# Half of a symmetric similarity matrix by transposes instead of matmuls, in a fused conv, attention and expert kernel

## The chip, the cores and the metric

The kernel runs on one core of a Trainium2 chip. The metric is the device time of one execution in microseconds (us), median of three runs. The core has a matrix engine (TensorE, "PE"; its weight loads are listed apart as "PEld"), a vector engine (DVE), a scalar engine (ACT), a GpSimd engine (POOL) and a queue engine that starts the transfers (SP).

## The reference

The input is 32 images of 128 channels by 32 x 32 pixels, all float32. For each image:

```python
x = x + conv3x3(group_norm(x)) + bias            # layer 0
t = tokens(x)                                    # 1024 tokens of 128 channels
u = layer_norm(t)
xn = u / norm(u)
sim = softmax(xn @ xn.T / 0.5, axis=-1)          # 1024 x 1024
sim = sim + softmax(sim, axis=-2)
y = u - 0.1 * (sim @ u)
t = t + layer_norm(y) * w + b
z = layer_norm(t)
t = t + top2_of_8_experts(z)                     # router, 8 dense experts, gated
```

The matrix `xn @ xn.T` is symmetric, and so is its exponential before the division by the row sums.

## The kernel before

**Tiling.** An image is 1024 tokens, cut into T = 8 tiles of 128 (`t`, `k`) or 2 halves of 512 (`h`). There are 32 images; several are in work at once, each at another stage.

**Stages of an image.** Group norm (`group_*`, `gn_round`, `low_gn`); the convolution as 27 float32r matmuls for each half (`conv`, called in three parts of nine), which all go to the one bank `ps_conv`; its result is added to the input by `conv_out`, transposed to tokens by `misc_x1` and copied by `x1_copy`. Then the first layer norm: `first_stats`, `first_norms` on DVE, `first_scales` on POOL, `normalise` on ACT, and `misc_xn` transposes the unit tokens back, which `xn_round` and `low_xn` split in a high and a low float32r part, `xnhi` and `xnlo`.

**Similarity.** For each token tile t, `sim` makes 128 rows of the similarity in `ps_sim` (two banks, one buffer): for each half three float32r matmuls of 128 x 128 weights and 512 columns, high by high, high by low and low by high. `exp_sim` on ACT takes exp of the 1024 columns into `es[:, t, :]` and sums each row into `rsum`. `sim` of the next tile waits for that. `es` has one buffer, so `exp_sim` of tile t also waits until `scale_rows` has read tile t of the image before. When all eight tiles are there, `inverse_sums` takes the reciprocals, `misc_rinv` and `rinv_copy` spread them over the partitions, and for each k come `scale_rows` (DVE), `exp_s` (ACT), `both_softmaxes` (DVE) and `attend` (PE, float32).

**The rest.** `attention_residual`, two more layer norms (`second_*`, `residual_norm`, `third_*`), `misc_z`, the router (`misc_router`, `logits`, `two_largest`, `gates`), the gates' transposes `misc_gates` with two ACT copies for each half (`gate_copy`, `gate_parts`). SP writes the gate rows to memory (`store_gates`) and reads each back over all partitions (`spread_gates`, 512 KB each, ring of three). `gate_tokens` multiplies on DVE, `expert` is two float32 products for each expert, `expert_bias` and `add_t1` add into the same `ps_ffn`, `out_copy` and `store` end the image.

**Order.** Each engine has its own queue and works strictly in the order that is written out by hand in the `run` function of its block; this is called once for each step, with images named from `past3` to `next4` by their distance. What belongs to one image thus lies in several steps, and the distances on one engine needn't be those on another. All waits are on semaphores. `ps_misc` is one bank that all the small transposes share; `reader` is the semaphore of whoever must have read it before the next may write.

Of the kernel before, what the change touches and what calls it, by code (L numbers as in the profile page):

```python
# [56 lines left out]
def build(nc, x, conv_w, conv_b, ln_w, ln_b, router_w, router_b, expert_w, expert_b,  # L57
# [13 lines left out]
    with ExitStack() as ctx:  # L71
# [60 lines left out]
        rsum = [sb(f"rsum_{p}", [P, T]) for p in range(2)]  # L132
        rinv = sb("rinv", [P, T])
# [123 lines left out]
        s_outc = sem("s_outc")  # L257
        s_stored = [sem(f"s_stored{h}") for h in range(NH)]
# [45 lines left out]
        def _(sp):  # L304
# [10 lines left out]
            def run(it):  # L315
                next4, past2, past3 = (it.image(d) for d in (4, -2, -3))
# [23 lines left out]
                if past3:  # L340
                    spread_gates(past3, 6)
                    spread_gates(past3, 7)
                if past2:
                    store_gates(past2)
                    spread_gates(past2, 0)
                    spread_gates(past2, 1)
                    spread_gates(past2, 2)
                    spread_gates(past2, 3)
                    spread_gates(past2, 4)
                if next4:  # L350
                    load(next4)
                if past3:
                    store(past3)
                if past2:
                    spread_gates(past2, 5)
# [6 lines left out]
        def _(pe):  # L362
# [5 lines left out]
            def run(it):  # L368
                next3, next2, next1, now, past1, past2, past3 = (it.image(d) for d in (3, 2, 1, 0, -1, -2, -3))


                if next2:
                    reader = (s_gve, next2.n + 1)
                elif past2:
                    reader = (s_lg, past2.n + 1)
                elif next1:
                    reader = (s_xnlo, NH * next1.n + 2)
                elif now:
                    reader = (s_rb, NH * now.n + 2)
                elif past3:  # L380
                    reader = (s_gt, 2 * NH * past3.n + 4)
# [123 lines left out]
                if past2:  # L505
                    misc_gates(past2, 0)
                if next1:
                    sim(next1, 4)
                if past3:
                    expert(past3, 6)  # L510
                if past2:
                    misc_gates(past2, 1)
                if past3:
                    expert(past3, 7)
                if next2:
                    conv(next2, 0, 18, 27)
                if next1:
                    sim(next1, 5)
                if now:
                    attend(now, 3)  # L520
                if next2:
                    conv(next2, 1, 0, 9)
                if next1:
                    sim(next1, 6)
                if past1:
                    misc_z(past1, 0)
                if next2:
                    conv(next2, 1, 9, 18)
                if past1:
                    misc_z(past1, 1)  # L530
                if next2:
                    conv(next2, 1, 18, 27)
                    misc_x1(next2, 0)
                if next1:
                    sim(next1, 7)
                if next2:
                    misc_x1(next2, 1)
                if past2:
                    expert(past2, 0)
                if now:  # L540
                    attend(now, 4)
                if next1:
                    misc_rinv(next1, 0)
                if now:
                    attend(now, 5)
                if next1:
                    misc_rinv(next1, 1)
                if now:
                    attend(now, 6)
                if past2:  # L550
                    expert_bias(past2)
                if now:
                    attend(now, 7)
                if past2:
                    expert(past2, 1)
                if next2:
                    misc_xn(next2, 0)
                if past2:
                    add_t1(past2, 0)
                    expert(past2, 2)  # L560
                if next2:
                    misc_xn(next2, 1)
                if past2:
                    add_t1(past2, 1)
                    expert(past2, 3)
                if past1:
                    misc_router(past1)
                if past2:
                    expert(past2, 4)
                if next2:  # L570
                    sim(next2, 0)
                if next3:
                    misc_gmean(next3)
# [4 lines left out]
                if next2:  # L578
                    sim(next2, 1)
                if next1:  # L580
                    attend(next1, 1)
                if next2:
                    sim(next2, 2)
                if next1:
                    attend(next1, 2)
                if next3:
                    conv(next3, 0, 0, 9)
                if next2:
                    sim(next2, 3)
                if next3:  # L590
                    conv(next3, 0, 9, 18)
                if past2:
                    expert(past2, 5)
# [4 lines left out]
        def _(act):  # L598
# [4 lines left out]
            def run(it):  # L603
                next3, next2, next1, now, past1, past2 = (it.image(d) for d in (3, 2, 1, 0, -1, -2))
# [84 lines left out]
                if next1:  # L689
                    exp_s(next1, 0)  # L690
                if next2:
                    xn_round(next2, 1)
                if next1:
                    exp_s(next1, 1)
                    exp_s(next1, 2)
                if next2:
                    exp_sim(next2, 0)
                    exp_sim(next2, 1)
                if next3:
                    gn_round(next3)  # L700
                if next2:
                    exp_sim(next2, 2)
                if next1:
                    exp_s(next1, 3)
                if past1:
                    gate_exp(past1)
                if next2:
                    exp_sim(next2, 3)
                if next1:
                    exp_s(next1, 4)  # L710
                if past1:
                    gate_copy(past1, 0)
                    gate_parts(past1, 0)
                    gate_copy(past1, 1)
                    gate_parts(past1, 1)
                if next2:
                    exp_sim(next2, 4)
                    unit_tokens(next2)
                if past2:
                    out_copy(past2, 0)  # L720
                if next2:
                    exp_sim(next2, 5)
                if next1:
                    exp_s(next1, 5)
                if past2:
                    out_copy(past2, 1)
# [4 lines left out]
                if next2:  # L731
                    exp_sim(next2, 6)
                if next1:
                    exp_s(next1, 6)
                    exp_s(next1, 7)
# [5 lines left out]
                if next2:  # L741
                    exp_sim(next2, 7)
                    rinv_copy(next2, 0)
                    rinv_copy(next2, 1)
                if next3:
                    normalise(next3, 0)
                    normalise(next3, 1)
                    xn_round(next3, 0)
            iterations(act, NB, run)
# [3 lines left out]
        def _(pool):  # L753
# [3 lines left out]
            G.memset(gnlo[:].bitcast(F32), 0.0).then_inc(s_gnpad, 1)  # L757
            pool.wait_ge(s_nhalf, 1)
            pool.wait_ge(s_const, 16 * CONST_LOADS)

            def run(it):
                next1, now, past1, past2, past3 = (it.image(d) for d in (1, 0, -1, -2, -3))
# [46 lines left out]
                if past3:  # L809
                    third_scale(past3)  # L810
                if now:
                    first_scales(now)
                if past1:
                    residual_bias(past1)
                if next1:
                    group_scale(next1)
                if past2:
                    second_scale(past2)
# [4 lines left out]
        def _(dve):  # L823
# [16 lines left out]
                                   op0=ALU.mult, op1=ALU.add).then_inc(s_wsplit, 3)  # L840

            def run(it):
# [187 lines left out]
                if past3:  # L1030
                    gate_tokens(past3, 5)
                if past1:
                    second_stats(past1, 0)
                if past2:
                    logits(past2)
                if now:
                    both_softmaxes(now, 1)
                if next2:
                    group_variance(next2)
                if now:  # L1040
                    scale_rows(now, 3)
# [126 lines left out]
```

## Time and profile before

| what | value |
|---|---|
| median of 3 runs | 2109.62 us (2108.24 to 2113.11) |
| profiled execution, its own time | 2111.65 us |
| its span, first to last instruction | 2109.5 us |
| mean granted TensorE clock | 0.977 |
| PE busy, share of the span | 95% |
| DVE | 82% |
| ACT | 53% |
| POOL | 19% |

Busy times of PE are modelled: a matmul's record reaches to the end of its way through the array, and the next begins before that. What a matmul holds the engine for is read from the distance between the starts of neighbours in the timeline. DVE and ACT records overlap their neighbours a little too.

### The profile page before, as it was taken

The page shows a single profiled execution, that of the slowest core. Times are in us where ns is not written, and L with a number is a line of the kernel's source. Part 1 is how long each engine was busy: PE and PEld are TensorE (multiplying, and loading weights), DVE is VectorE, ACT ScalarE, POOL GpSimd, SP SyncE. Part 2 cuts the span into 40 slices and gives each one's busy share as a digit, 9 for nine tenths or more (in the row PEclk, how much of TensorE's full clock was granted, in tenths as well). Part 3 has the DMA queues.
Part 4 walks back from the last instruction along what each step waited for, and adds up shares of the span by engine and source line. Part 5 has one row for each costly group of instructions (what it writes and reads, how often), then busy time and mean ns, then how long its engine had stood idle before and what let it go on. Part 6 is the DMA issues. An engine that isn't in the chain of part 4 may idle for free. (4 is left out here: it accounts for less than half of the span.)

```text
span 2109.5 us, 35088 instructions
## 1 busy us (share of the span) xinstructions
PE 1996.2 (95%) x10624; PEld 1517.7 (72%) x10624; DVE 1722.2 (82%) x5062; ACT 1121.4 (53%) x2305; POOL 398.1 (19%) x327
## 2 busy tenths in 40 slices
PE   3688999999999999999999999999999999999877
PEld 2577777777777777777777777777777777777543
DVE  2267888888889888889888888988888898888874
ACT  1456565555555555555655556565555556555430
POOL 1112212222120222212021212212121211222110
PEclk9799999999999999999999999999999999999988
DMA  1000222222322122222211232222122222212234
GB/s 58 11 11 11 81 81 71 69 93 101 101 91 84 67 68 92 100 101 90 80 71 64 96 100 100 91 80 72 61 100 100 93 91 83 76 52 90 91 112 169
DMA packets 52837, 171.59 MB, mean 81 GB/s; under 512 B 6608, under 2 KB 7144, under 8 KB 52712
## 3 DMA queue, kind: packets, MB, share of 16 engines
q1 hardware_dynamic: 52712, 170.30, 23.8%
q14 instruction: 93, 0.76, 0.1%
q8 instruction: 32, 0.52, 0.1%
HBM read 152.45 MB, written 17.83 MB: 81 GB/s over the span
## 5 line engine op out<-in xcount | busy, mean ns | idle before, releaser
L413 PEld LDWEIGHTS ps_att<-u,s 128*128 128x128 f32 x4096 | 489.9, 193 | 36.6 <-issue 25.6
L413 PE MATMUL ps_att<-u,s 128*128 128x128 f32 x4096 | 507.0, 277 | 1.5 <-DVE s L939 1.5
L422 PE MATMUL ps_ffn<-zg,ew 128*128 128x512 f32 x1024 | 494.6, 607 | 9.0 <-DVE zg L1028 8.9
L609 ACT ACTIVATE es<-ps_sim 128x1024 f32<-128x1024 f32 x256 | 261.4, 1021 | 303.0 <-PE ps_sim L391 302.8
L1028 DVE TENSOR_TENSOR zg<-zT,gb 128x1024 f32<-128x1024 f32 x256 | 309.3, 1219 | 84.9 <-DMA gb<-gate_rows 64.8
L615 ACT ACTIVATE fx<-s 128x1024 f32<-128x1024 f32 x256 | 269.1, 1052 | 136.6 <-DVE s L932 134.6
L932 DVE TENSOR_TENSOR s<-es,rbc 128x1024 f32<-128x1024 f32 x256 | 311.4, 1228 | 34.0 <-ACT rbc L621 31.8
L939 DVE SCALAR_TENSOR_TENSOR s<-fx,ci,s 128x1024 f32<-128x1024 f32 x256 | 328.9, 1285 | 9.1
L422 PEld LDWEIGHTS ps_ffn<-zg,ew 128*128 128x128 f32 x1024 | 183.1, 194 | 147.5 <-issue 129.8
L401 PE MATMUL ps_conv<-gnhi,cwhi 128*128 128x512 f32 x576 | 255.9, 444 | 6.8 <-DVE gnlo L891 5.7
L401 PE MATMUL ps_conv<-gnlo,cwhi 128*128 128x512 f32 x576 | 235.2, 408 | 0.0
L401 PE MATMUL ps_conv<-gnhi,cwlo 128*128 128x512 f32 x576 | 234.9, 408 | 0.0
L389 PE MATMUL ps_sim<-xnhi 128*128 128x512 f32 x512 | 227.6, 445 | 6.5 <-DVE xnlo L921 4.5
L391 PE MATMUL ps_sim<-xnhi,xnlo 128*128 128x512 f32 x512 | 204.7, 400 | 0.0
L390 PE MATMUL ps_sim<-xnlo,xnhi 128*128 128x512 f32 x512 | 203.2, 397 | 0.0
L674 ACT ACTIVATE xnt<-x1t,l1nbn,l1a 128x128 f32<-128x128 f32 x256 | 102.0, 480 | 125.1 <-POOL l1nbn L784 125.1
L765 POOL TENSOR_TENSOR l1rs<-l1ve,nhalf 128x8 f32<-128x8 f32 x32 | 52.4, 1637 | 568.0 <-DVE l1ve L907 568.0
L765 POOL TENSOR_TENSOR l3rs<-l3ve,nhalf 128x8 f32<-128x8 f32 x32 | 52.4, 1636 | 507.4 <-DVE l3nm L978 507.4
L401 PEld LDWEIGHTS ps_conv<-gnhi,cwhi 128*128 128x128 f32 x576 | 110.3, 191 | 36.8 <-issue 8.2
L401 PEld LDWEIGHTS ps_conv<-gnhi,cwlo 128*128 128x128 f32 x576 | 110.1, 191 | 31.0
L401 PEld LDWEIGHTS ps_conv<-gnlo,cwhi 128*128 128x128 f32 x576 | 110.4, 192 | 29.2 <-issue 6.5
L389 PEld LDWEIGHTS ps_sim<-xnhi 128*128 128x128 f32 x512 | 98.4, 192 | 33.7 <-issue 11.2
(103 smaller groups left out, 2619.3 us busy)
## 6 DMA issues: line engine op xcount, KB each, us to landing
gb<-gate_rows SPq DMA_DIRECT2D x256, 512.0 KB, 3.8
xc<-x SPq DMA_DIRECT2D x32, 512.0 KB, 4.7
out<-outc SPq DMA_DIRECT2D x64, 256.0 KB, 4.8
gate_rows<-grow SPq DMA_DIRECT2D x32, 32.0 KB
es<-conv_w SPq DMA_DIRECT2D x1, 576.0 KB
ew<-expert_w SPq DMA_DIRECT2D x1, 512.0 KB
ident<-identity SPq DMA_DIRECT2D x1, 64.0 KB
gmat<-group_mean SPq DMA_DIRECT2D x1, 64.0 KB
```

What stands on the lines that cost most here:

```text
L389: mm(half(ps_sim, h), tile(hi, t), half(hi, h), start=True, stop=False)
L390: mm(half(ps_sim, h), tile(hi, t), half(lo, h), start=False, stop=False)
L391: m = mm(half(ps_sim, h), tile(lo, t), half(hi, h), start=False, stop=True)
L401: m = mm(rows(ps_conv[:]), wts[:, tap, :], padded(src, h, tap // KS, tap % KS), start=(n == 0), stop=(n == TAPS * PARTS - 1))
L413: m = mm(tile(ps_att, t), tile(s1[k % RING], t), u[g.par][:, k, :], start=(k == 0 and t % TPH == 0), stop=(k == T - 1), skip_group_check=True)
L422: m = mm(half(ps_ffn, h), ew[:, e, :], half(zg[e % ZG_RING], h), start=(e == 0), stop=(e == E - 1), skip_group_check=True)
L609: A.activation(es[:, t, :], ps_sim[:], ACT.Exp, scale=INV_TEMP, accum_out=rsum[g.par][:, t:t + 1]).then_inc(s_e_tile, 1)
L615: A.activation(fx[k % 2][:], s1[k % RING][:], ACT.Exp, accum_out=csum[g.par][:, k:k + 1]).then_inc(s_f_tile, 1)
L765: return G.tensor_tensor(dst, src, nhalf[:].to_broadcast([P, src.shape[1]]), ALU.pow)
L932: V.tensor_tensor(s1[k % RING][:], es[:, k, :], rbc[:], ALU.mult).then_inc(s_s_tile, 1)
L939: V.scalar_tensor_tensor(out=s1[k % RING][:], in0=fx[k % 2][:], scalar=ci[g.par][:, k:k + 1], in1=s1[k % RING][:], op0=ALU.mult, op1=ALU.a ...
L1028: V.tensor_tensor(zg[e % ZG_RING][:], zT[g.par][:], gb[e % GB_RING][:], ALU.mult).then_inc(s_zg, 1)
```

## The change

`sim` of tile t makes only the blocks from the diagonal on by matmul: columns from t*128 to 1024, so the half that holds the diagonal has 512, 384, 256 or 128 columns, and for t of 4 and more the first half has none. The t blocks left of the diagonal are PE transposes of blocks of exp that are already in `es`. `exp_sim` copies these to `es[:, t, :]` with an Identity activation that also sums them into a new `rlow`, and takes exp of the rest, summed into `rsum`. `inverse_sums` adds the two sums first. `rlow` is zeroed once by POOL.

The orders of PE, ACT, POOL, DVE and SP are rewritten. The border of a step lies elsewhere, so the distances in the names shift; beside that, work changes place within the step. The functions called are the same, each once for each image and index. The diff is cut to its core:

```diff
                 def sim(g, t):
                     pe.wait_ge(s_xnlo, NH * g.n + NH)
                     pe.wait_ge(s_e_tile, T * g.n + t)
                     hi, lo = xnhi[g.par], xnlo[g.par]
-                    for h in range(NH):
-                        mm(half(ps_sim, h), tile(hi, t), half(hi, h), start=True, stop=False)
-                        mm(half(ps_sim, h), tile(hi, t), half(lo, h), start=False, stop=False)
-                        m = mm(half(ps_sim, h), tile(lo, t), half(hi, h), start=False, stop=True)
+                    for j in range(t):
+                        nc.tensor.transpose(tile(ps_sim, j), tile(es[:, j, :], t), ident[:])
+                    for h in range(t // TPH, NH):
+                        a, b = max(t * P, h * HALF), (h + 1) * HALF
+                        mm(ps_sim[:, a:b], tile(hi, t), hi[:, a:b], start=True, stop=False)
+                        mm(ps_sim[:, a:b], tile(hi, t), lo[:, a:b], start=False, stop=False)
+                        m = mm(ps_sim[:, a:b], tile(lo, t), hi[:, a:b], start=False, stop=True)
                     m.then_inc(s_sim_ps, 1)
...
                 def exp_sim(g, t):
...
-                    A.activation(es[:, t, :], ps_sim[:], ACT.Exp, scale=INV_TEMP,
+                    at = t * P
+                    if t:
+                        A.activation(es[:, t, 0:at], ps_sim[:, 0:at], ACT.Identity,
+                                     accum_out=rlow[g.par][:, t:t + 1])
+                    A.activation(es[:, t, at:HW], ps_sim[:, at:HW], ACT.Exp, scale=INV_TEMP,
                                  accum_out=rsum[g.par][:, t:t + 1]).then_inc(s_e_tile, 1)
...
                 def inverse_sums(g):
...
-                    V.reciprocal(rinv[:], rsum[g.par][:]).then_inc(s_rinv, 1)
+                    V.tensor_tensor(rtot[:], rsum[g.par][:], rlow[g.par][:], ALU.add).then_inc(s_rtot, 1)
+                    dve.wait_ge(s_rtot, g.n + 1)
+                    V.reciprocal(rinv[:], rtot[:]).then_inc(s_rinv, 1)
...
+            for p in range(2):
+                G.memset(rlow[p][:], 0.0).then_inc(s_nhalf, 1)
...
+            dve.wait_ge(s_nhalf, 3)
```

The new orders, one line for an engine's stretch (the image's distance in brackets):

```
PE    xn0[n2] attend7[now] add_t1_0[p2] xn1[n2] add_t1_1 expert2[p2] router[p1] sim0[n2] expert3 gmean[n3]
      attend0[n1] gvar sim1 expert4 attend1 sim2 bias[p2] expert5 conv_h0_a[n3] gates0[p1] sim3 expert6
      conv_h0_b gates1 conv_h0_c sim4 expert7 attend2 conv_h1_a sim5 z0[now] conv_h1_b z1 conv_h1_c x1_0[n3]
      attend3 x1_1 sim6 expert0[p1] sim7 attend4 expert1[p1] rinv0[n2] attend5 rinv1 attend6
ACT   exp_s3[n1] exp_sim3[n2] gate_copy1[p1] unit_tokens[n2] gate_parts1[p1] exp_s4 out_copy0[p2] exp_sim4
      z_tokens0,1[now] z_copy0 exp_sim5 out_copy1 exp_s5 z_copy1 x1_copy0,1[n3] exp_sim6,7 exp_s6,7 rinv_copy0[n2]
      normalise0[n3] rinv_copy1 normalise1 xn_round0 exp_s0[n2] xn_round1 exp_s1 exp_sim0,1[n3] gn_round[n4]
      gate_exp[now] exp_s2 exp_sim2 gate_parts0[now] gate_copy0
DVE   ... both_softmaxes3,4[now] gate_tokens0,1,2[p2] both_softmaxes5 conv_out1[n2] first_stats0[n2]
      scale_rows7 first_stats1 first_norms[n2] group_stats_done[n3] gate_tokens3 group_aggregate inverse_sums[n1]
      both_softmaxes6,7 gate_tokens4 scale_rows0[n1] low_xn0[n2] scale_rows1 attention_residual0[now] low_xn1 ...
POOL  group_scale[n3] second_scale[now] residual_bias[n2] third_scale[now] first_scales[n3]
SP    spread5[p2] load[n4] spread6,7[p2] store[p3] store_gates[p1] spread0,1,2,3,4[p1]
```

Before, two parts of conv and three groups of four transposes lay between `sim(6)` and `sim(7)` on PE; ACT ran `gate_copy` and `gate_parts` of both halves one right after the other; DVE had `gate_tokens(2)` and `group_stats` between `first_stats(1)` and `first_norms`, and other products between `gate_tokens` 0, 1 and 2.

## Rows read from the trace of the kernel before

**Rows 1.** The page's part 1: busy time, share of the span, instructions of each engine.

```profile
PE 1996.2 (95%) x10624; PEld 1517.7 (72%) x10624; DVE 1722.2 (82%) x5062; ACT 1121.4 (53%) x2305; POOL 398.1 (19%) x327
```

**Rows 2.** Windows: length, busy time of each engine, PEclk, DMA share, GB/s.

```profile
122.00:305.00 183.00, 169.37 (x943) 139.04 (x942) 143.04 (x426) 107.52 (x222) 36.77 (x30) 0.95 0.13 44
305.00:1939.00 1634.00, 1620.99 (x8832) 1241.78 (x8831) 1420.01 (x4174) 925.59 (x1907) 332.35 (x266) 1.00 0.25 86
1939.00:2109.50 170.50, 133.86 (x564) 80.47 (x562) 119.10 (x366) 52.53 (x110) 14.61 (x10) 0.89 0.33 115
...
1000.00:1061.00 61.00, 60.77 (x333) 46.66 (x332) 53.50 (x158) 34.96 (x72) 12.37 (x11) 1.00 0.25 86
...
1038.00:1040.00 2.00, 2.00 (x17) 1.85 (x17) 0.64 (x1) 2.00 (x5) 0.98 (x2) 1.00 0.99 379
```

**Rows 3.** Timeline of PE in one period: start, us, instruction, count, idle before.

```profile
1001.85 0.66 PE L442 MATMUL ps_misc<-ident,xnt 128*128 128x128 f32 x4 [0.21 <-ACT xnt L674]
...
1005.58 1.88 PE L422 MATMUL ps_ffn<-zg,ew 128*128 128x512 f32 x4
1007.30 1.85 PE L464 MATMUL ps_misc<-rw,zT 128*128 128x8 f32 x16
...
1014.34 0.48 PE L389 MATMUL ps_sim<-xnhi 128*128 128x512 f32 x1
...
1015.79 1.95 PE L413 MATMUL ps_att<-u,s 128*128 128x128 f32 x16
...
1022.94 0.39 PE L389 MATMUL ps_sim<-xnhi 128*128 128x512 f32 x1
...
1024.30 0.40 PE L401 MATMUL ps_conv<-gnhi,cwhi 128*128 128x512 f32 x1
...
1037.48 1.95 PE L413 MATMUL ps_att<-u,s 128*128 128x128 f32 x16
1039.18 0.48 PE L401 MATMUL ps_conv<-gnhi,cwhi 128*128 128x512 f32 x1
...
1042.84 0.60 PE L442 MATMUL ps_misc<-ident,yv 128*128 128x128 f32 x4
1043.19 0.49 PE L401 MATMUL ps_conv<-gnhi,cwhi 128*128 128x512 f32 x1
1043.52 0.40 PE L401 MATMUL ps_conv<-gnlo,cwhi 128*128 128x512 f32 x1
1043.76 0.40 PE L401 MATMUL ps_conv<-gnhi,cwlo 128*128 128x512 f32 x1
...
1049.91 0.60 PE L442 MATMUL ps_misc<-ident,x1c 128*128 128x128 f32 x4
...
1062.88 0.66 PE L442 MATMUL ps_misc<-ident,xnt 128*128 128x128 f32 x4
```

**Rows 4.** Groups by line: busy us, mean ns of one, idle before.

```profile
L609 ACT ACTIVATE es<-ps_sim 128x1024 f32<-128x1024 f32 x256 | 261.4, 1021 | 303.0 <-PE ps_sim L391 302.8 <-DVE s L932 0.3
...
L609 ACT ACTIVATION_READ_ACCUMULATOR es<-ps_sim 128x1 f32 x256 | 49.4, 193 | 0.0
...
L442 PE MATMUL ps_misc<-ident,yv 128*128 128x128 f32 x256 | 40.2, 281 | 13.0 <-ACT yv L681 9.2 <-ACT zT L637 3.9
...
L621 ACT COPY rbc<-ps_misc 128x512 f32<-128x512 f32 x64 | 37.5, 586 | 124.6 <-PE ps_misc L442 124.6
```

**Rows 5.** Timeline of DVE in the same period, between x1 and the first scales.

```profile
1053.01 1.22 DVE L1028 TENSOR_TENSOR zg<-zT,gb 128x1024 f32<-128x1024 f32 x1
...
1055.46 0.17 DVE L907 TENSOR_SCALAR l1ve<-l1mv 128x8 f32<-128x8 f32 x1
```

**Rows 6.** Timeline of SP in the same period: gate rows out, then spread.

```profile
1033.47 0.28 SPq L331 DMA_DIRECT2D gate_rows<-grow  x1
1035.33 11.79 SPq L337 DMA_DIRECT2D gb<-gate_rows  x5
```

**Rows 7.** Timeline of DVE: the first gate product of that image.

```profile
1039.36 1.22 DVE L1028 TENSOR_TENSOR zg<-zT,gb 128x1024 f32<-128x1024 f32 x1 [1.58 <-DMA gb<-gate_rows]
```

More of the change, by code:

```diff
@@ L132, in build @@
         rsum = [sb(f"rsum_{p}", [P, T]) for p in range(2)]
+        rlow = [sb(f"rlow_{p}", [P, T]) for p in range(2)]
+        rtot = sb("rtot", [P, T])
         rinv = sb("rinv", [P, T])
@@ L315, in run @@
             def run(it):
-                next4, past2, past3 = (it.image(d) for d in (4, -2, -3))
+                next4, past1, past2, past3 = (it.image(d) for d in (4, -1, -2, -3))
                 def load(g):
@@ L368, in run @@
             def run(it):
-                next3, next2, next1, now, past1, past2, past3 = (it.image(d) for d in (3, 2, 1, 0, -1, -2, -3))
-                if next2:
-                    reader = (s_gve, next2.n + 1)
-                elif past2:
[L375 to L381, printed above, removed]
+                next3, next2, next1, now, past1, past2 = (it.image(d) for d in (3, 2, 1, 0, -1, -2))
+                if next1:
+                    reader = (s_rb, NH * next1.n + 2)
+                elif next2:
+                    reader = (s_x1t, NH * next2.n + 2)
+                elif past1:
+                    reader = (s_zT, NH * past1.n + 2)
+                elif past2:
+                    reader = (s_gt, 2 * NH * past2.n + 4)
                 else:
@@ L503, in misc_gates @@
                     m.then_inc(s_gt_ps, 1)
[L505 to L514, printed above, removed]
-                if next2:
[L516 to L551, printed above, removed]
+                if next2:
+                    misc_xn(next2, 0)
                 if now:
@@ L579, in run @@
                     sim(next2, 1)
+                if past2:
+                    expert(past2, 4)
                 if next1:
@@ L583, in run @@
                     sim(next2, 2)
+                if past2:
+                    expert_bias(past2)
+                    expert(past2, 5)
+                if next3:
+                    conv(next3, 0, 0, 9)
+                if past1:
+                    misc_gates(past1, 0)
+                if next2:
+                    sim(next2, 3)
+                if past2:
+                    expert(past2, 6)
+                if next3:
+                    conv(next3, 0, 9, 18)
+                if past1:
+                    misc_gates(past1, 1)
+                if next3:
+                    conv(next3, 0, 18, 27)
+                if next2:
+                    sim(next2, 4)
+                if past2:
+                    expert(past2, 7)
                 if next1:
@@ L586, in run @@
                 if next3:
-                    conv(next3, 0, 0, 9)
+                    conv(next3, 1, 0, 9)
                 if next2:
-                    sim(next2, 3)
+                    sim(next2, 5)
+                if now:
+                    misc_z(now, 0)
                 if next3:
-                    conv(next3, 0, 9, 18)
-                if past2:
-                    expert(past2, 5)
+                    conv(next3, 1, 9, 18)
+                if now:
+                    misc_z(now, 1)
+                if next3:
+                    conv(next3, 1, 18, 27)
+                    misc_x1(next3, 0)
+                if next1:
+                    attend(next1, 3)
+                if next3:
+                    misc_x1(next3, 1)
+                if next2:
+                    sim(next2, 6)
+                if past1:
+                    expert(past1, 0)
+                if next2:
+                    sim(next2, 7)
+                if next1:
+                    attend(next1, 4)
+                if past1:
+                    expert(past1, 1)
+                if next2:
+                    misc_rinv(next2, 0)
+                if next1:
+                    attend(next1, 5)
+                if next2:
+                    misc_rinv(next2, 1)
+                if next1:
+                    attend(next1, 6)
             iterations(pe, NB, run)
@@ L603, in run @@
             def run(it):
-                next3, next2, next1, now, past1, past2 = (it.image(d) for d in (3, 2, 1, 0, -1, -2))
+                next4, next3, next2, next1, now, past1, past2 = (it.image(d) for d in (4, 3, 2, 1, 0, -1, -2))
                 def exp_sim(g, t):
@@ L761, in run @@
             def run(it):
-                next1, now, past1, past2, past3 = (it.image(d) for d in (1, 0, -1, -2, -3))
+                next3, next2, now = (it.image(d) for d in (3, 2, 0))
                 def inv_sqrt(dst, src):
@@ L1064, in run @@
                     gate_tokens(past3, 7)
                 if past1:
-                    residual_norm(past1, 1)
+                    third_variance(past1)
+                if now:
+                    both_softmaxes(now, 2)
+                    scale_rows(now, 4)
+                if next2:
+                    conv_out(next2, 0)
+                if next3:
+                    group_stats(next3)
                 if now:
                     scale_rows(now, 5)
-                if past1:
-                    third_stats(past1, 0)
@@ L1071, in run @@
[L1071 removed]
+                    scale_rows(now, 6)
                     both_softmaxes(now, 3)
[L1073 to L1077 removed]
+                    both_softmaxes(now, 4)
                 if past2:
                     gate_tokens(past2, 0)
+                    gate_tokens(past2, 1)
+                    gate_tokens(past2, 2)
                 if now:
[L1081 to L1083 removed]
@@ L1107, in run @@
                 if next1:
+                    inverse_sums(next1)
+                if now:
+                    both_softmaxes(now, 6)
+                    both_softmaxes(now, 7)
+                if past2:
+                    gate_tokens(past2, 4)
+                if next1:
                     scale_rows(next1, 0)
-                if past2:
-                    gate_tokens(past2, 3)
+                if next2:
+                    low_xn(next2, 0)
                 if next1:
```

202 lines of the change are left out of this document (92 added, 110 removed).

## The prediction, made before the run

> **What bounds the kernel now.** I began with the busy shares: PE 95%, DVE 82%, ACT 53% [rows 1]. A share over the whole span mixes stages, so I went to the windows [rows 2]. From 305 to 1939 us PE is busy 1620.99 of 1634 us at a granted clock of 1.00 (2.4 GHz): 13 us idle in some 27 images. In a single period DVE is busy 53.50 of 61 us and ACT 34.96. So the middle is bound by PE, and DVE has 7.5 us to spare for each image. In the last 170.5 us PE is busy 133.86 us; there it isn't the bound.
>
> The next view is PE's timeline, read by the distance between starts [rows 3]. The same block of transposes returns after 1062.88 - 1001.85 = 61.03 us, which is the period. A `sim` between two parts of conv takes 1024.30 - 1022.94 = 1.36 us, so 0.227 for a matmul of 512 columns. One behind a float32 product takes 1.45 (1014.34 to 1015.79), 0.09 more for the change of kind. Three of the eight follow conv and five don't: 3 x 1.36 + 5 x 1.45 = 11.33 us for an image. An attend is 16 instructions of 128 columns, each with its own weights, in 1.70 us (1037.48 to 1039.18): 0.106 each.
>
> **PE, part by part.** The columns of one of the three products fall from 8192 to 4608. Of 48 matmuls 18 stay 512 wide: 18 x 0.227 = 4.09 us. Six each become 384, 256 and 128 wide. No row shows a float32r matmul narrower than 512. In proportion to columns they would take 0.170, 0.114 and 0.057; the nearest row for 128 columns behind 128 fresh weights is attend's 0.106 [rows 3], so I take 0.170, 0.114 and 0.106: 6 x 0.39 = 2.34 us. The lower bound is proportion throughout, 2.05; the upper one, that a narrow matmul holds PE as long as a wide one, 18 x 0.227 = 4.09.
>
> The 28 transposes (0 + 1 + ... + 7) are of the kind that `misc_z` makes. Four of them and the first conv matmul behind take 1043.52 - 1042.84 = 0.68 us; less 0.24 for a conv matmul (1043.52 to 1043.76) that is 0.44, or 0.109 each with the change of kind in it, and by starts alone 0.35 / 4 = 0.088 [rows 3]. I take attend's 0.106, between the two: 28 x 0.106 = 2.97 us, with 0.088 and 0.109 as bounds (2.46 and 3.05). The change of kind costs 0.09 in the six sims that don't follow conv, 0.54, and in the upper bound in all eight, 0.72.
>
> Together 4.09 + 2.34 + 2.97 + 0.54 = 9.94 us against 11.33: 1.39 us less for an image. The bounds are 4.09 + 2.05 + 2.46 + 0.54 = 9.14 (2.19 less) and 4.09 + 4.09 + 3.05 + 0.72 = 11.95 (0.62 more). The transposes thus eat most of what the matmuls give: 44% of the columns go, but only an eighth of the stage's time.
>
> In the groups by line one such transpose is listed with 281 ns [rows 4], which is how long its record lasts, not how long it holds the engine. The Trainium skill (TensorE: Matmul & The Clock Gate, Part 4: PE-mode transpose) gives about 275 ns for one in a kernel's context, and says that transposes don't count as activity for the clock gate. The record agrees with that figure, but the distance between starts does not. Priced at 275 ns the 28 would cost 7.7 us and the change would lose.
>
> **ACT.** Columns stay 1024 for each tile; new is one more instruction and its accumulator read in seven tiles. From 1021 ns for 1024 columns and 586 for 512 [rows 4] the fixed part is 0.15 us, and the read is 0.19: at most 0.34 x 7 = 2.4 us, with records overlapping perhaps 1. ACT has 26 us idle in a period [rows 2], so it is hidden by that. Where this cover could fail is the chain sim, copy, exp, next sim: PE waits in order, and behind a waiting `sim` stand the attends. The tightest place is now `sim(6)`, one expert, `sim(7)`. The expert gives 1.72 us (1005.58 to 1007.30) [rows 3]. The chain needs 0.16 for the last matmul's record beyond its slot (0.39 against 0.23), and 1.02 + 0.15 + 0.19 on ACT: 1.5 us. It just fits; if the accumulator read counts twice, PE waits 0.2 us in each image, which would be 6 us in all.
>
> **DVE, POOL, start.** The addition and its wait cost about 0.3 us of the 7.5 idle. The two memsets and the wait for them lie before the first image, behind the loads of constants: nothing, and below a microsecond if not hidden.
>
> **The orders.** I laid the new PE order end to end with the distances above and looked at who must be ready. From `x1(1)` to `xn(0)` PE has two sims, two experts, three attends and two rinv blocks, about 11.8 us; before it was 1062.88 - 1049.91 = 13.0 and PE waited 0.21 for it [rows 3]. The need falls as well, because the gate product and the group statistics that held up `first_norms` from 1053.01 to 1055.46 are gone [rows 5]: 13.0 - 2.4 = 10.6, which is under 11.8. So nothing is late there. Moved DMAs are the same in number: SP still issues eight spreads, one write of gate rows, one load and two stores for an image. In SP's new order `load` now waits between spreads, and the store stands ahead of `store_gates`; both are of earlier images and ready by then, so I cost SP's order at nothing, covered by the time that the gate write waits for ACT anyway. I take no gain for the 0.21 us waits either, and none for fill and drain.
>
> **The sum.** PE-bound periods: 1634 / 61.03 = 26.8, and of the three in 122 to 305 us, where PE is busy 93% [rows 2], I count 2.2. That is 29 x 1.39 = 40 us. The profiled execution took 2111.65 us (span 2109.5), 2 us above the median of 2109.62; its span and the median are equal for this purpose. 2109.6 - 40 = 2070 us. The bounds of the unknown prices: 29 x 2.19 = 64, so 2046, and 29 x 0.62 = 18 more, so 2128.
>
> **Rivals.** First, narrow matmuls don't shrink. If only the 128-wide ones cost what a float32 product of 128 columns costs, two instructions or 0.212, that adds 6 x 0.106 = 0.64 us, and 29 x 0.75 leaves 2088 (chance 0.12). If all narrow ones cost 0.227 it is the upper bound, 2128, slower (0.06). Nothing in the trace decides this, since all float32r rows are 512 wide.
>
> Second, the order of DVE becomes the bound. Its idle time falls from 7.5 to 61.0 - 1.4 - 53.8 = 5.8 us, and now the three gate products 0, 1, 2 stand in a row, with `both_softmaxes(5)` and `conv_out(1)` behind them, for which `x1(1)` and so all later PE work waits. Their rows come from memory: write issued 1033.47, spreads from 1035.33, first product at 1039.36 after waiting 1.58 [rows 6, 7], so 5.9 us; at 379 GB/s [rows 2] each further 512 KB is 1.4 us, so the third is there after 8.7. ACT's `unit_tokens` moreover stands now before `gate_parts(1)`, which starts the write. By my layout DVE reaches the first product 6.8 us after the write can start, so the wait is near nothing; from 2 us earlier on it decides. It gives back up to 1.4 us an image with 1.4 us of waiting (2110, no change) and ends slower beyond: 3 us more make 2110 + 29 x 1.6 = 2156. I hold it for partly true at most: 2095 to 2125 (0.18: 0.02 faster, 0.07 same, 0.09 slower).
>
> Third, transposes hold PE for their 281 ns: 28 x 0.175 = 4.9 us more, 3.5 above the present, 2211. Against it stand four of them with the change of kind in 0.44. A fallen clock belongs here too: against it stands the granted 1.00 in a stretch with 48 transposes an image already, and the longest new run, seven, is 0.75 us. Both together 0.04. The Trainium skill's sentence on the clock gate (same page and section) would have the clock fall here; this trace doesn't bear it out.
>
> Fourth, everything at its cheap bound and the 13 us idle partly gone: 2046 (0.10). The forecast itself has 0.50, with 2057 to 2083 as its own range.
>
> **How the numbers follow.** What this kernel's measurement can tell from no change is about 0.2%, 4 us. Faster: 0.50 + 0.10 + 0.12 + 0.02 = 0.74; same 0.07; slower 0.06 + 0.09 + 0.04 = 0.19. The range from 2042 to 2115 holds the forecast, the cheap bound, the 0.212 case and about half of the second rival; outside are 2128, 2211 and the rest of it.
>
> **What would show it.** In the timeline: narrow matmuls at 0.17, 0.11 and 0.106 by their starts, transposes at 0.09 to 0.11, `sim(7)` near 1.2 us; a period near 59.6; PE still over 98% busy in the middle at clock 1.00; no wait of `sim(7)` for ACT above 0.2. It would be wrong if the 128-wide ones show 0.2 or more, if DVE's waits for gate transfers grow beyond 2 us an image, or if PE's idle time in the middle is well above 13 us.

## The result, and the profile after

The changed kernel took 2039.17 us (median of 4, 2035.40 to 2039.75) against 2110.55 for the kernel before, a ratio of 0.9657 with a 95% interval of 0.9644 to 0.9669. That is 71 us less where 40 were forecast, and just below the range (2042). The profiled execution took 2035.4 us.

The page's busy times and the windows of the kernel after, to set beside [rows 1, 2]:

```profile
PE 1929.3 (95%) x11136; PEld 1502.6 (74%) x11136; DVE 1729.3 (85%) x5094; ACT 1155.3 (57%) x2753; POOL 415.1 (20%) x329
```

```profile
122.00:305.00 183.00, 171.01 (x1077) 142.59 (x1076) 159.88 (x468) 113.47 (x276) 42.62 (x35) 0.99 0.16 56
305.00:1866.00 1561.00, 1552.79 (x9126) 1218.76 (x9124) 1403.19 (x4149) 943.44 (x2251) 341.19 (x260) 1.00 0.26 88
1866.00:2033.60 167.60, 131.70 (x616) 83.20 (x614) 123.04 (x382) 55.79 (x128) 15.00 (x10) 0.92 0.36 117
```

PE still bounds the middle: it is idle for 8 of 1561 us, at a granted clock of 1.00. DVE has 158 us idle there, 6 for an image. So the new bound is the old one with less work. The timeline of PE after, `sim(5)` behind conv and ahead of z, then the end of `sim(6)`, then `sim(7)`:

```profile
1000.70 0.71 PE L391 MATMUL ps_sim<-ident,es 128*128 128x128 f32 x5
1001.16 0.42 PE L394 MATMUL ps_sim<-xnhi 128*128 128x384 f32 x1
1001.42 0.33 PE L395 MATMUL ps_sim<-xnlo,xnhi 128*128 128x384 f32 x1
1001.59 0.34 PE L396 MATMUL ps_sim<-xnhi,xnlo 128*128 128x384 f32 x1
1001.77 0.60 PE L447 MATMUL ps_misc<-ident,yv 128*128 128x128 f32 x4
...
1010.46 0.28 PE L395 MATMUL ps_sim<-xnlo,xnhi 128*128 128x256 f32 x1
1010.58 0.28 PE L396 MATMUL ps_sim<-xnhi,xnlo 128*128 128x256 f32 x1
1010.70 1.88 PE L427 MATMUL ps_ffn<-zg,ew 128*128 128x512 f32 x4
1012.41 0.93 PE L391 MATMUL ps_sim<-ident,es 128*128 128x128 f32 x7
1013.10 0.31 PE L394 MATMUL ps_sim<-xnhi 128*128 128x128 f32 x1
1013.24 0.28 PE L395 MATMUL ps_sim<-xnlo,xnhi 128*128 128x128 f32 x1
1013.35 0.28 PE L396 MATMUL ps_sim<-xnhi,xnlo 128*128 128x128 f32 x1
1013.46 2.00 PE L418 MATMUL ps_att<-u,s 128*128 128x128 f32 x16
```

By the starts a matmul of 384 columns holds PE for 0.17 us, one of 256 for 0.12, one of 128 for 0.11, and seven transposes for 0.69. `sim(7)` takes 1.05 us. The eight sims of this image sum to 9.83 us by their starts, where 9.94 was forecast.

The period is best read from an operation that comes once for each image. This is DVE's copy of the group mean, first in the kernel before and then in the one after: the seventh image, two or three neighbours late in the run, and the last.

```profile
336.11 0.15 DVE L869 COPY gmean<-ps_misc 128x1 f32<-128x1 f32 x1
...
1692.30 0.15 DVE L869 COPY gmean<-ps_misc 128x1 f32<-128x1 f32 x1
1753.28 0.15 DVE L869 COPY gmean<-ps_misc 128x1 f32<-128x1 f32 x1
...
1875.24 0.15 DVE L869 COPY gmean<-ps_misc 128x1 f32<-128x1 f32 x1
```

```profile
317.35 0.15 DVE L888 COPY gmean<-ps_misc 128x1 f32<-128x1 f32 x1
...
1690.30 0.15 DVE L888 COPY gmean<-ps_misc 128x1 f32<-128x1 f32 x1
1749.43 0.16 DVE L888 COPY gmean<-ps_misc 128x1 f32<-128x1 f32 x1
1808.58 0.16 DVE L888 COPY gmean<-ps_misc 128x1 f32<-128x1 f32 x1
```

Of the 75.9 us between the two profiled spans, 18.8 lie before the seventh image, 47.9 in the 25 periods from there to the last, and 9.2 after it. The first and last part together are 28 us, where the forecast counted four periods besides these 25, 5.6 us. In the middle the plain period fell from 60.98 to 59.1 us. Ten of the 25 are longer, 62.4 before and 60.4 after; every second one is where the loop over pairs of images turns.

### The profile page after: what moved, and what is told of

Read it like the earlier page. It is cut to its first block, busy times and chain, and to the rows that moved or that the text cites. A ratio compares the mean times of both kernels' runs of the same rounds, so it can differ in the third digit from the quotient of the medians.

```text
span 2033.6 us, 36567 instructions
## 1 busy us (share of the span) xinstructions
PE 1929.3 (95%) x11136; PEld 1502.6 (74%) x11136; DVE 1729.3 (85%) x5094; ACT 1155.3 (57%) x2753; POOL 415.1 (20%) x329
## 4 chain that ended last, share of the span: by engine, by line
PE 77%; DVE 10%; issue 6%; ACT 1%; DVEq 0%; DMA 0%; ACTq 0%; POOL 0%; POOLq 0%
PE ps_att L418 19%; PE ps_conv L406 19%; PE ps_ffn L427 18%; PE ps_misc L447 5%; PE ps_sim L391 4%; PE ps_sim L394 2%; PE ps_sim L396 2%; PE ps_sim L395 2%; PE ps_misc L469 2%; DVE zg L1049 1%; PE ps_misc L506 1%; PE ps_ffn L441 1%; DVE s L960 1%; DVE l2st L866 1%; DVE s L953 1%
## 5 line engine op out<-in xcount | busy, mean ns | idle before, releaser
L406 PE MATMUL ps_conv<-gnhi,cwhi 128*128 128x512 f32 x576 | 264.6, 459 | 18.2 <-DVE gnlo L910 17.2
L616 ACT ACTIVATE es<-ps_sim 128x128 f32<-128x128 f32 (+6 forms) x224 | 132.6, 592 | 205.1 <-PE ps_sim L396 205.0
L618 ACT ACTIVATE es<-ps_sim 128x1024 f32<-128x1024 f32 (+7 forms) x256 | 164.7, 643 | 115.8 <-PE ps_sim L396 115.8
L806 POOL TENSOR_TENSOR x1b<-x1t,lnb 128x1024 f32<-128x1024 f32 x32 | 104.4, 3262 | 317.2 <-DVE t L988 317.2
L394 PE MATMUL ps_sim<-xnhi 128*128 128x512 f32 (+3 forms) x384 | 154.4, 402 | 4.4 <-DVE xnlo L940 4.4
L391 PE MATMUL ps_sim<-ident,es 128*128 128x128 f32 x896 | 136.1, 275 | 10.4 <-ACT es L618 10.4
L391 PEld LDWEIGHTS ps_sim<-ident,es 128*128 128x128 f32 x896 | 110.1, 144 | 39.0 <-issue 16.7
L396 PE MATMUL ps_sim<-xnhi,xnlo 128*128 128x512 f32 (+3 forms) x384 | 134.7, 351 | 0.0
L395 PE MATMUL ps_sim<-xnlo,xnhi 128*128 128x512 f32 (+3 forms) x384 | 134.6, 350 | 0.0
L406 PEld LDWEIGHTS ps_conv<-gnlo,cwhi 128*128 128x128 f32 x576 | 110.6, 192 | 31.8 <-issue 10.5
```

Of the source, the lines that this page charges most:

```text
L391: nc.tensor.transpose(tile(ps_sim, j), tile(es[:, j, :], t), ident[:])
L394: mm(ps_sim[:, a:b], tile(hi, t), hi[:, a:b], start=True, stop=False)
L395: mm(ps_sim[:, a:b], tile(hi, t), lo[:, a:b], start=False, stop=False)
L396: m = mm(ps_sim[:, a:b], tile(lo, t), hi[:, a:b], start=False, stop=True)
L406: m = mm(rows(ps_conv[:]), wts[:, tap, :], padded(src, h, tap // KS, tap % KS), start=(n == 0), stop=(n == TAPS * PARTS - 1))
L618: A.activation(es[:, t, at:HW], ps_sim[:, at:HW], ACT.Exp, scale=INV_TEMP, accum_out=rsum[g.par][:, t:t + 1]).then_inc(s_e_tile, 1)
```

## The experiments

**The two halves of the change, apart.** The first kernel is the one after with the old `sim` and `exp_sim` (the zero sums in `rlow` are still added); the second is the one before with the new similarity and the old orders.

```diff
 # e1_old_sim_new_orders: kernel after
-  t transposes, matmuls from the diagonal on; copy and exp
+  for h in range(NH): three matmuls of 512 columns; one exp of 1024 columns
 # e2_new_sim_old_orders: kernel before
-  for h in range(NH): three matmuls of 512 columns; one exp of 1024 columns
+  t transposes, matmuls from the diagonal on; copy and exp; sums added in inverse_sums
```

> The kernel after with the old similarity (all 48 matmuls, one exp for each tile), the new orders kept. Theory A, the two parts add: the similarity is worth 1.6 us for each of 29 images that PE bounds (11.4 less 9.7 us by the distances between starts in the two traces), some 47 us, and the orders the other 24, most of it in the first six images (19 us) and the last four (9): 2086 us. Rival B, the orders only make room for the new similarity and are worth nothing alone: 2105 to 2115. Rival C, the orders are the whole gain: 2040.

> The kernel before with the new similarity, split activation and added sums, all engine orders as before. Theory A: 2110 - 47 = 2063 us, period 61.0 - 1.6 = 59.4 us, first and last images as before. Rival B, the similarity is the whole gain: 2040. Rival C, the old orders can't use a faster PE, since their waits are laid to the old lengths: 2095 to 2110.

Measured: 2075.40 (ratio 0.9822, 0.9809 to 0.9836) and 2082.55 (0.9859, 0.9844 to 0.9874), both against 2112.85. The orders alone are worth 37 us and the similarity alone 30; in the first kernel neither B nor C holds, and A (2086) had the orders too small; the second lies between its A (2063) and its C (2095), so the old orders use only a part of what PE saves. The same three stretches of the profiled span, worked out from the same copy:

| kernel | to the seventh image | 25 periods | from the last | span |
|---|---|---|---|---|
| before | 336.1 | 1539.1 | 234.3 | 2109.5 |
| new similarity, old orders | 330.0 | 1513.7 | 236.1 | 2079.8 |
| old similarity, new orders | 321.6 | 1523.7 | 227.0 | 2072.3 |
| after | 317.4 | 1491.2 | 225.0 | 2033.6 |

The orders take 14.5 us from the first images, 15.4 from the middle and 7.3 from the end. In the middle 9 us are shorter plain periods (60.98 to 60.61), and 6 are the ten longer ones, which exceed the plain by 0.85 us instead of 1.45. Where a stretch ends depends on the operation that marks it: by DVE's logits (`lg<-ps_misc`, later in an image's life) the same gain splits into 17.7, 18.0 and 1.7 us.

For the start the timeline of PE in the kernel before shows the place, at the fourth image of the run, and below it the same place with the new orders (old similarity):

```profile
203.80 0.66 PE L442 MATMUL ps_misc<-ident,xnt 128*128 128x128 f32 x4 [1.56 <-ACT xnt L674]
206.62 0.99 PE L442 MATMUL ps_misc<-ident,xnt 128*128 128x128 f32 x4 [2.17 <-DVE xnlo L921]
209.10 3.55 PE L464 MATMUL ps_misc<-rw,zT 128*128 128x8 f32 x16 [1.49 <-DVE xnlo L921]
```

```profile
192.66 0.60 PE L443 MATMUL ps_misc<-ident,xnt 128*128 128x128 f32 x4
193.10 1.95 PE L414 MATMUL ps_att<-u,s 128*128 128x128 f32 x16
195.13 0.63 PE L443 MATMUL ps_misc<-ident,xnt 128*128 128x128 f32 x4
197.46 2.82 PE L465 MATMUL ps_misc<-rw,zT 128*128 128x8 f32 x16 [1.70 <-DVE xnlo L932]
```

As long as there are no experts yet, nothing in the old order stands between `xn(0)`, `xn(1)`, the router and the next sim, and PE waits three times, 5.2 us; the router then runs 3.55 us instead of 1.85 [rows 3]. In the new order `attend(7)` stands between, and 1.7 us of waiting is left.

The waits are the smaller part of the gain. The router is slow because the granted clock behind the waits is 0.50, the lower of the two levels (1.2 GHz), where it is 1.00 in the middle [rows 2]. These are the windows of the router in the kernel before, then of everything from the first image's copy to the seventh's, in the kernel before and with the new orders alone:

```profile
209.00:213.00 4.00, 3.90 (x17) 3.91 (x18) 2.54 (x11) 1.42 (x4) 0.00 (x0) 0.50 0.00 0
17.00:336.10 319.10, 271.79 (x1408) 218.39 (x1409) 204.79 (x572) 159.36 (x322) 56.27 (x50) 0.91 0.12 39
```

```profile
17.00:321.60 304.60, 261.04 (x1397) 209.64 (x1398) 209.72 (x577) 158.70 (x321) 53.77 (x50) 0.95 0.12 41
```

PE's idle time falls from 47.3 to 43.6 us only; its busy time, which is modelled, falls by 10.8 us with nearly the same instructions, at a mean granted clock of 0.95 instead of 0.91. No run holds the clock apart from the waits.

**Transposes twice.**

```diff
 # kernel after
-  for j in range(t):
+  for j in range(t), each twice:
       nc.tensor.transpose(tile(ps_sim, j), tile(es[:, j, :], t), ident[:])
```

> The kernel after with each of the 28 transposes issued twice to the same place. If PE still bounds the middle, each added one costs its distance between starts, 0.098 us: 2.75 us for an image, 29 images, 80 us more than the kernel after, 2119. Rival, DVE or a hand-off has become the bound: less than 40 us more. Rival, a transpose holds PE for its record of 0.275 us: 7.7 us for an image, 220 more. If transposes don't keep the clock up, the granted clock in the middle falls below 1.00.

Measured: 2198.27 (1.0405, 1.0390 to 1.0419), 159 us above the kernel after, twice what was expected. The plain period is 62.23 us, 3.12 more, or 0.111 for each added transpose; over 25 periods that is 78 us, the expected size. Most of the rest, 66 us, is at the turn of the loop, where a period takes 69 to 71 us. PE's timeline and the windows around one turn:

```profile
1016.71 1.69 PE L391 MATMUL ps_sim<-ident,es 128*128 128x128 f32 x14
1018.16 0.30 PE L394 MATMUL ps_sim<-xnhi 128*128 128x128 f32 x1
...
1028.36 0.65 PE L447 MATMUL ps_misc<-ident,xnt 128*128 128x128 f32 x4 [1.67 <-issue]
1031.78 3.19 PE L418 MATMUL ps_att<-u,s 128*128 128x128 f32 x16 [2.76 <-issue]
```

```profile
974.00:1026.00 52.00, 51.61 (x309) 40.86 (x310) 44.36 (x141) 30.65 (x76) 12.07 (x10) 1.00 0.26 83
1026.00:1036.00 10.00, 5.57 (x38) 5.30 (x37) 3.39 (x4) 2.82 (x7) 0.00 (x0) 0.83 0.34 108
```

Fourteen transposes in a row hold PE for 1.45 us, 0.104 each, and the granted clock stays at 1.00 in the 52 us, which hold 56 transposes, as many as an image has. The two long waits carry "issue": nothing in the profile held PE back but its own next instructions.

**The copy on ACT twice.**

```diff
 # kernel after, in exp_sim for t > 0, behind the copy
+  A.activation(idle[:, 0:min(at, 768)], ps_sim[:, 0:min(at, 768)], ACT.Identity,
+               accum_out=idlesum[:, t:t + 1])
```

> The kernel after with a second Identity activation behind each copy in the similarity, of the same columns (at most 768) with its own sums, to a scratch buffer: 5 us more of ACT for each image. The step tested is that ACT's part is hidden by its 25 us of idle time except between sim(6) and sim(7), where one expert of 1.72 us covers a chain of about 1.5. Theory: there the added 0.9 us lets PE wait 0.7 us for each image, 20 us in all, and the other sims wait nothing: 2059. Rival, all is hidden: 2039. Rival, ACT's work lies on the path in every tile: 5 us for each image, 2180.

Measured: 2078.36 (0.9838, 0.9825 to 0.9852), 39 us more instead of 20. Of the 42.5 us between the spans 10.8 fall before the seventh image and 28.9 in the middle, 1.2 for an image. A wait is where it was expected, in front of `sim(7)`:

```profile
1036.39 0.98 PE L393 MATMUL ps_sim<-ident,es 128*128 128x128 f32 x7 [0.51 <-ACT es L622]
```

That is 0.5 of the 1.2 us. Between 400 and 1800 us DVE's addition of the row sums, moreover, waits 1.8 us an image for exp (0.3 in the kernel after); that this makes up the rest was not tried. A quarter of the added ACT work reaches the end, which is neither hidden nor on the path in every tile.

**One hand-off at a time.** `e6` is the kernel before with `first_norms` moved; `e9` is the kernel after with the old place; `e8` swaps two neighbours on PE in the kernel after.

```diff
 # e6, DVE order of the kernel before
   first_stats0, first_stats1
-  inverse_sums, gate_tokens2, group_stats, group_stats_done, first_norms, group_aggregate
+  first_norms, inverse_sums, group_stats, group_stats_done, gate_tokens2, group_aggregate
 # e9, DVE order of the kernel after
   first_stats1
-  first_norms, group_stats_done, gate_tokens3, group_aggregate, inverse_sums   (group_stats earlier)
+  gate_tokens3, group_stats, group_stats_done, first_norms, group_aggregate, inverse_sums
 # e8, PE order of the kernel after
-  misc_xn0, attend7, add_t1_0, misc_xn1
+  attend7, misc_xn0, add_t1_0, misc_xn1
```

> The kernel before, old similarity and old orders, with one hand-off of the new orders: DVE does first_norms right behind first_stats, ahead of a gate product and the group statistics. Theory, the way from x1 to xn through DVE, POOL and ACT is what the orders shorten: 2.4 us less of it ends the two waits of 0.2 us in each image (26 x 0.4 = 10 us) and takes 1.3 us from each of the first six (8 us): 2092. Rival, the order of PE alone does it: 2110.

> The kernel after with the old hand-off: a gate product and the group statistics stand again between first_stats and first_norms on DVE, 2.4 us more on the way from x1 to xn. Theory: the way needs 13.0 us where PE has 11.8 of other work: 1.2 us in each image and 8 in the first six, 2078. Rival, there is slack for it: 2039.

> The kernel after with one swap on PE: attend(7) ahead of xn(0), so that xn(1) follows xn(0) with only add_t1 between. Theory, attend(7) between the two is what covers the copy and the subtraction that free their bank (1.3 us): 0.9 us of waiting in each image, 23 us, and 8 more in the first images where nothing else is there: 2070. Rival, no change: 2039.

Measured: e6 2110.86 (0.9989, 0.9980 to 0.9998), nothing to speak of; e9 2086.63 (0.9879, 0.9864 to 0.9894), 47 us above the kernel after; e8 2078.84 (0.9845, 0.9832 to 0.9858), 40 above. In the middle e9 costs 1.7 us for a plain period and e8 1.28; the seventh image comes 10.5 and 5.6 us later. In e6 PE and its weight loads no longer wait for xn, but for the row sums, which now stand behind `first_norms` on DVE. The waits between 400 and 1800 us (total, times, longest), in the kernel before and in e6:

```profile
PEld ps_misc L442 <- ACT xnt L674: 21.2, 22, 1.0
PE ps_misc L442 <- ACT xnt L674: 2.3, 11, 0.2
```

```profile
PEld ps_misc L442 <- DVE rinv L927: 15.6, 23, 1.0
PE ps_misc L442 <- DVE rinv L927: 11.2, 23, 0.8
```

One wait was exchanged for another of about the same size. So one move out of the new orders gives nothing, and one move back costs 40 us or more. In PE's waits between 400 and 1800 us of e8 the cause is the expected one. In those of e9 it is the copies of the row sums, since the group statistics stand there ahead of `inverse_sums` too; e9 thus doesn't price the way from x1 to xn alone.

```profile
PE ps_misc L447 <- DVE xnlo L940: 24.3, 23, 1.1
```

```profile
PE ps_misc L447 <- ACT rbc L630: 30.0, 23, 1.4
```

**Without the loop.** In four kernels the steps are all written out, the work and the orders unchanged.

```diff
-    for i in range(-AHEAD, begin): run(Iteration(0, i, images))
-    with eng.Fori(0, pairs) as pair: ...
-    for i in range(begin + 2 * pairs, images + BEHIND): run(Iteration(0, i, images))
+    for i in range(-AHEAD, images + BEHIND): run(Iteration(0, i, images))
```

> The kernel after with all steps written out instead of a loop over pairs of images, the same work in the same order. In the kernel after the period alternates between 59.1 and 60.4 us, the longer one where the loop turns. Theory, the turn of the loop costs 1.3 us thirteen times: 2039 - 17 = 2022 us. Rival, the extra is the fetching of instructions that weren't there yet and straight code pays it everywhere: 2039 or more, and each period 60 or longer.

> The kernel before with all steps written out instead of a loop over pairs, old similarity and old orders. Its period alternates between 60.98 and 62.40 us. If the extra 1.4 us is the turn of the loop, as it was in the kernel after: 13 x 1.4 = 18 us less, 2093, each period 61.0. Rival, in the old orders it is a hand-off between two images of unlike parity: 2110, the period still alternates.

> The new similarity in the old orders, all steps written out. With the loop its period was 60.3 to 61.0 us, where 61.0 - 1.6 = 59.4 was due by the distances between starts. Theory, the missing 0.9 us is waits of the old orders at x1 and xn, which have nothing to do with the loop: the period stays at 60.3, 2077 us. Rival, it is the loop: 59.4 and 2050.

> The old similarity in the new orders, all steps written out. Theory, in the new orders nearly all of the 1.6 us that the similarity saves on PE reaches the period: 59.15 + 1.6 = 60.8 at most, some 2066, so that the similarity is worth 40 us here against 14 in the old orders. Rival, the new orders without the new similarity are as fast as with it, bound by DVE: 59.2 and 2025.

| | with the loop | written out | ratio written out | plain period |
|---|---|---|---|---|
| old similarity, old orders | 2110.55 | 2093.25 | 0.9913 (0.9899 to 0.9926) | 60.96 |
| new similarity, old orders | 2082.55 | 2078.89 | 0.9838 (0.9825 to 0.9852) | 60.4 |
| old similarity, new orders | 2075.40 | 2066.38 | 0.9780 (0.9767 to 0.9794) | 60.61 |
| new similarity, new orders | 2039.17 | 2024.77 | 0.9585 (0.9572 to 0.9598) | 59.15 |

All four came within 3 us of what was expected of them. For the kernels before and after that is in part luck: thirteen turns were counted, but only ten periods are longer. In the 25 periods writing out takes 14.5 us from the kernel before and 11.8 from the kernel after; the rest lies outside them. The last one beats both kernels. Its windows show PE without a gap:

```profile
305.00:1855.00 1550.00, 1549.97 (x9135) 1220.99 (x9134) 1405.86 (x4150) 945.60 (x2251) 321.01 (x261) 1.00 0.27 90
```

With the turns gone the parts can be read cleanly: the similarity is worth 14 us in the old orders and 42 in the new ones; the orders are worth 27 with the old similarity and 54 with the new. Where the old orders lose a part of what PE saves is shown in the waits of e11 between 400 and 1800 us (23 images):

```profile
PEld ps_misc L444 <- ACT xnt L680: 20.9, 23, 1.0
...
PE ps_misc L444 <- ACT zT L643: 7.3, 23, 0.4
PEld ps_misc L444 <- ACT yv L687: 5.7, 23, 0.3
```

The waits for xnt were there in the straight kernel before too (18.8 us); those for z and its copies, 0.6 us an image, are new. The period lacks about 1 us (1.46 us are saved in the new orders, 0.52 in the old). On ACT the old order has `exp_sim(6)`, `exp_s(6)` and `exp_s(7)` between the two copies of z. That this is why the copies are late was not tried.

**Fewer changes of kind.** In the straight-line kernel `sim(4)` and `sim(5)` do their matmuls first.

```diff
-  transposes, then matmuls
+  if t in (4, 5): matmuls, then transposes; else as before
```

> The straight-line kernel with the new similarity and orders, and in sim(4) and sim(5), which follow conv and are followed by float32 work, the float32r matmuls ahead of the transposes. By the starts a change from float32 to float32r costs 0.09 us; this spares two for each image: 59.15 - 0.18, 5 us in all, 2020. Rival, the change of kind costs nothing by itself and the distances only shift: 2025.

Measured: 2026.00 (0.9586, 0.9573 to 0.9599), no change; the period stays 59.17. PE's timeline at `sim(4)`:

```profile
1048.30 0.39 PE L395 MATMUL ps_sim<-xnhi,xnlo 128*128 128x512 f32 x1
1048.53 0.60 PE L387 MATMUL ps_sim<-ident,es 128*128 128x128 f32 x4
1048.96 1.88 PE L428 MATMUL ps_ffn<-zg,ew 128*128 128x512 f32 x4
```

Four transposes with a float32 product behind them take 0.43 us, with a float32r matmul behind them 0.35 and then 0.09 until that is under way [rows 3]. So the "change of kind" reads as a share of the transposes' own time, and moving it away saved nothing.

## Why the prediction was right and wrong

- **PE, part by part: right.** Each price was within 0.01 us: narrow matmuls shrink with their columns down to the floor of 0.11 that attend's instructions showed [rows 3], and a transpose costs 0.10 to 0.11. So the rival "narrow matmuls don't shrink" fell, in both its forms. The saving of 40 us measured 36 in the new orders with the loop (2075.40 - 2039.17) and 42 without it (2066.38 - 2024.77). In the old orders the same work saved 30 and 14, so that PE's shorter work reaches the end was right for the new orders only.
- **The orders: wrong, and here is the miss.** The step that failed is "I take no gain for the 0.21 us waits either, and none for fill and drain". The new orders are worth 37 us with nothing else changed. The prediction laid the new order end to end in the steady middle only, to see whether something comes late, and never laid the first images that way; there, by the gmean copy, 14.5 of the 37 us lie. The waits at xn that it saw in the middle, 0.2 us each, are 5.2 us in the fourth image, and behind them the granted clock is 0.50: the prediction had no term for the clock outside the middle. In the middle itself 15.4 us were put at nothing, 9 of them plain periods and 6 turns of the loop.
- **Hidden ACT work: right, and narrow.** In the middle of the kernel after PE never waits for exp; the weight loads of `sim(7)` do, by 0.5 us (22 times). The prediction's own terms would not have given a wait: a second accumulator read makes its chain 1.71 us, still under the 1.72 of the expert. That the cover between `sim(6)` and `sim(7)` is nearly used up was shown by the doubled copy, but its price was under-estimated by half: the expectation had no term for the first images (10.8 us) nor for the row sums.
- **DVE as the bound: fell.** Gate products wait for their transfers 0.3 us in the whole middle of the kernel after, below. What the prediction didn't see is the one engine wait that PE kept, at the turn of the loop:

```profile
DVE l2st L866 <- issue: 28.5, 10, 3.1
...
PE ps_conv L406 <- DVE gnlo L910: 8.2, 10, 1.0
...
DVE zg L1049 <- DMA gb<-gate_rows: 0.3, 1, 0.3
```

- **Transposes at their record's length, or at a fallen clock: fell.** A record of 275 ns is again listed for the new transposes, and 0.111 us is what one more adds to the period. With 76 of them in an image, and with 104 away from the turns of the loop, the granted clock was 1.00. The Trainium skill (TensorE: Matmul & The Clock Gate, Part 4: PE-mode transpose) says that a transpose doesn't count as busy time for the clock gate in the same way; no effect of that shows here.
- **Additive parts: only with the loop.** 37 + 30 = 67 of 71 us looks like two independent gains. Written out, the parts alone are 27 and 14 and together 68. Some 9 of the 30 us that the similarity saves in the old orders with the loop are cheaper turns (0.5 us instead of 1.4, ten times). The new orders are what lets the period follow PE's shorter work.

What stays open is which moves give the 7 us at the end and those of the middle, why a turn costs less in the mixed kernels, and how much of the start is clock alone. The orders of PE, ACT and DVE were not exchanged one by one: by the semaphores each engine would then wait for another for ever, which no run shows. Only single moves were tried.

## What to carry to other kernels

When a change also rewrites the order of the queues, price that as a change of its own: lay it out for the first and last images too, where half the work is absent, waits were up to ten times as long (2.17 us for 0.21), and the clock may be lower behind them. If an engine is busy all the time, a saving on it reaches the end only as far as the waits around it have slack, and one hand-off moved alone may just change the name of the wait. A matmul's price is the distance between starts, not its record.

## What the runs showed of the hardware

The turn of a loop cost PE 1.4 us before and 1.3 after, and written-out code cost nothing in its place. That is so although it fetched more: the page's queue `q8 instruction` moved 0.56 MB in the kernel after and 1.47 MB in the same kernel written out. The Trainium skill (Runtime: NRT & Kernel Launch, Instruction fetch mechanics) says that a taken branch to code outside the window held on the chip waits for a fetch, and that kernels prefer full unrolling where possible; the traces agree that the written-out code is the faster, while that a turn's wait is such a fetch is not shown. In the kernel after, the wait named "issue" is DVE's, 2.9 us a turn, and PE feels it through conv's input. With 56 more transposes in the loop's two images, each a matmul and a weight load, PE itself waited at the turn (1.67 and 2.76 us in two places), its granted clock in those 10 us fell to a mean of 0.83, and that period was 8 us longer than a plain one. There `q8` moved 2.06 MB, while `q14 instruction` stayed at 0.79; so the added PE instructions went with more fetching. That this is the reason was not tried apart.

The lower clock level behind PE's waits showed at the start and end only: in the kernel before its mean was 0.95 and 0.89 in the first and last window, and 1.00 between them [rows 2].
